# A two-layer graph aggregation: destination one-hots as weights, and the gathered groups spread over the whole layer

### Which function is being tuned?

```python
def _sage_layer(x, src, dst, deg_inv, Wl, bl, Wr):       # N = 12500 nodes, 64 features, E = 200000 edges
    agg = jax.ops.segment_sum(x[src], dst, num_segments=n) * deg_inv
    h = agg @ Wl.T + bl + x @ Wr.T
    norm = jnp.maximum(jnp.linalg.norm(h, axis=-1, keepdims=True), EPS)
    return jax.nn.relu(h / norm)
...
x = _layernorm(x + _L0_gnn_ref(...))      # two edge MLPs of 128 hidden units, before the layers
h = _sage_layer(x, src, dst, ..., Wl0, bl0, Wr0)
h = _sage_layer(h, src, dst, ..., Wl1, bl1, Wr1)
x = _layernorm(x + h)
```

### What does the change do?

In `apply` a step's destination one-hots (128 x 512) become the weights, 128 columns at a time, and the 192 columns of source rows move: four matmuls in place of two, into two PSUM banks, with nodes on the partitions. At the end of a superblock VectorE adds the three pieces (`join_pieces`), TensorE transposes the sum (`turn_whole`), and one add of 512 columns to `acc` replaces three. ScalarE's copy of the middle piece goes. The 151 real gathered groups are spread evenly over all 1,568 steps of a layer; the nine padding groups are gone, and group windows have one PSUM slot in place of two.

```diff
-TABLE = PEG + SBS * POOLG
+TABLE = GROUPS
+REST = GROUPS - PEG
+RINGS = -(-REST // POOLG)
+LATE = 20
+TURNED = 10
...
-        TAKE = [49 * m // 5 + 10 for m in range(POOLG)]
-        ADDED = [at + 2 for at in TAKE]
+        PSG = 1
+        take = [n * STEPS // REST + 10 for n in range(REST)]
+        added = [at + 4 for at in take]
...
+            def psN(i, c):
+                return bank[2 + 2 * (i % 2) + c // 2][:, c % 2 * PW:(c % 2 + 1) * PW]
...
 @block.gpsimd
-                    for i in range(SBS):
-                        for m in range(POOLG):
-                            if m == 0:
-                                pool.wait_ge(t_nidx, i + 1)
-                            pool.wait_ge(t_S, POOLG * i + (m + 1))
-                            for q in range(TILES):
-                                pool.wait_ge(t_at, BLOCKS * i + max((TILES * m + q) * BLOCKS // (TILES * POOLG) - AHEAD, 0) + 1)
...
+                    for n in range(REST):
+                        m = n % POOLG
+                        if m == 0:
+                            pool.wait_ge(t_nidx, n // POOLG + 1)
+                        if n >= POOLG:
+                            pool.wait_ge(t_S, n - POOLG + 1)
+                        for q in range(TILES):
+                            pool.wait_ge(t_at, max((TILES * n + q) * STEPS // (TILES * REST) - AHEAD, 0) + 1)
...
 @block.vector
+                    def join_pieces(i):
+                        dve.wait_ge(t_ap, BLOCKS * i + BLOCKS)
+                        if i >= 1:
+                            dve.wait_ge(t_turn, i)
+                        for half in range(2):
+                            dve.tensor_copy(whole[:, 2 * half:2 * half + 2, :], piece(i, half, 0)).then_inc(t_hm, 1)
+                        for k in (1, 2):
+                            dve.wait_ge(t_hm, 6 * i + 2 * k)
+                            for half in range(2):
+                                v = whole[:, 2 * half:2 * half + 2, :]
+                                dve.tensor_tensor(v, v, piece(i, half, k), ALU.add).then_inc(t_hm, 1)
...
-                        add_window(at, psL[i % 2][0:D, :], SPAN, i, POOLG)
-                        add_window(at, psHM[i % 2][0:D, :], SPAN, i, POOLG + 1)
-                        dve.wait_ge(t_ms, i + 2)
-                        add_window(at, midsum[:, :], SPAN, i, POOLG + 2)
+                        dve.wait_ge(t_turn, i + 1)
+                        add_window(at, psT[0:D, :], SPAN, ("dense", i))
...
 @block.scalar
-                        act.copy(midsum[:, :], psHM[i % 2][D:2 * D, :]).then_inc(t_ms, 1)
...
 @block.tensor
-                        pe.matmul(psHM[i % 2][:, :], rows16[:, j % AR, t % 2, 0:2 * D], at_dst[:, t % DR, :],
-                                  start=(b == 0), stop=(b == BLOCKS - 1))
-                        pe.matmul(psL[i % 2][:, :], rows16[:, j % AR, t % 2, 2 * D:4 * D], at_dst[:, t % DR, :],
-                                  start=(b == 0), stop=(b == BLOCKS - 1)).then_inc(t_ap, 1)
+                        for c in range(SPAN // P):
+                            last = pe.matmul(psN(i, c), at_dst[:, t % DR, c * P:(c + 1) * P], rows16[:, j % AR, t % 2, :],
+                                             start=(b == 0 and c % 2 == 0), stop=(b == BLOCKS - 1), skip_group_check=True)
+                        last.then_inc(t_ap, 1)
+
+                    def turn_whole(i):
+                        pe.wait_ge(t_hm, 6 * i + 6)
...
+                        for c in range(SPAN // P):
+                            last = pe.transpose(psT[0:D, c * P:(c + 1) * P], whole[:, c, :], ident[:, :])
+                        last.then_inc(t_turn, 1)
```

More of the change, by code:

```diff
@@ L436, in _ @@
                 dve.memset(src_i[:, GROUPS:TABLE + POOLG, :], 0)
-                dve.memset(rel[:, GROUPS:TABLE, :], -1.0e6)
                 dve.memset(meta[:, :, :, :], 0.0)
@@ L447, in _ @@
                 dve.wait_ge(s_rowt, 1)
-                dve.memset(base0[:, GROUPS:TABLE], 0.0)
                 dve.tensor_copy(base0[:, 0:GROUPS], bank[4][0:1, 0:GROUPS]).then_inc(s_turned, 1)
@@ L1320, in build @@
         length = nc.values_load(length_i[0:1, 0:1], min_val=1, max_val=GROUPS)
-        ONE_SLOT = [0, 1, 2, 3] * 2 + [0, 1]
-        SUM_SLOT = [0, 1] * 5
-        TAKE = [49 * m // 5 + 10 for m in range(POOLG)]
-        ADDED = [at + 2 for at in TAKE]
[L1328 to L1339, removed]
+        ONES = 4
+        PSG = 1
+        take = [n * STEPS // REST + 10 for n in range(REST)]
+        added = [at + 4 for at in take]
+        due = {}
+        for n in range(REST):
+            due.setdefault(min(take[n], STEPS - 1), []).append(n)
+        filled = {}
+        for n in range(REST):
+            filled.setdefault(min(added[n], STEPS - 1), []).append(n)
+        order = []
+        for t in range(STEPS):
+            if t % BLOCKS == LATE and t > BLOCKS:
+                order.append(("dense", t // BLOCKS - 1))
+            order += [("rest", n) for n in filled.get(t, [])]
+        order.append(("dense", SBS - 1))
+        after = {what: k + 1 for k, what in enumerate(order)}
         for layer in range(2):
@@ L1348, in build @@
             at_dst = tmp(f"at_dst{layer}", [P, DR, SPAN], BF16)
-            rows16 = tmp(f"rows16{layer}", [P, AR, 2, 4 * D], BF16)
+            rows16 = tmp(f"rows16{layer}", [P, AR, 2, PW], BF16)
             metaf = tmp(f"metaf{layer}", [P, BLOCKS])
-            midsum = tmp(f"midsum{layer}", [D, SPAN])
+            whole = tmp(f"whole{layer}", [P, SPAN // P, D])
             frm = (x1, h1)[layer]
@@ L1376, in build @@
             t_cp = lsem("cp")
-            t_pad = lsem("pad")
             t_src = lsem("src")
@@ L1380, in build, with piece @@
             t_ap = lsem("ap")
-            t_ms = lsem("ms")
+            t_hm = lsem("hm")
+            t_turn = lsem("turn")
             psA = bank[0:AR]
-            psHM = bank[2:4]
-            psL = bank[4:6]
+            psT = bank[7]
+            def psN(i, c):
+                return bank[2 + 2 * (i % 2) + c // 2][:, c % 2 * PW:(c % 2 + 1) * PW]
+            def piece(i, half, k):
+                return bank[2 + 2 * (i % 2) + half][:, 0:2 * PW].rearrange("p (c k d) -> p c k d", c=2, k=XPCS)[:, :, k, :]
             def psG(slot):
-                return bank[6 + slot][0:D, 0:W]
+                return bank[6][0:D, slot * W:(slot + 1) * W]
             blocks_of = frm[0:NP, :].rearrange("(b p) d -> p b d", p=P)
@@ L1414, in _ @@
                 def _(pool):
-                    for i in range(SBS):
-                        for m in range(POOLG):
-                            if m == 0:
-                                pool.wait_ge(t_nidx, i + 1)
-                            pool.wait_ge(t_S, POOLG * i + (m + 1))
-                            for q in range(TILES):
-                                pool.wait_ge(t_at, BLOCKS * i + max((TILES * m + q) * BLOCKS // (TILES * POOLG) - AHEAD, 0) + 1)
[L1422 to L1425, removed]
+                    for n in range(REST):
+                        m = n % POOLG
[5 more added lines that the diff above has]
+                            pool.wait_ge(t_at, max((TILES * n + q) * STEPS // (TILES * REST) - AHEAD, 0) + 1)
+                            pool.sem_inc(t_open, 1)
+                            pool.indirect_dma_start(
+                                out=gb1[:, m, q, :], out_offset=None, in_=frm[:, :],
+                                in_offset=bass.IndirectOffsetOnAxis(ap=nidx[:, n // POOLG % 2, m, q:q + 1], axis=0)).then_inc(t_gat[m], 16)
                 @block.vector
@@ L1430, in indices @@
                         dve.tensor_copy(nidx[:, i % 2, :, :], src_i[:, POOLG * i + PEG:POOLG * i + PEG + POOLG, :]).then_inc(t_nidx, 1)
-                    dve.sem_inc(t_acc, ADDS)
                     indices(0)
@@ L1438, in _ @@
                     dve.tensor_scalar(base[:, 0:PEG], base0[:, 0:PEG], -float(W), None, ALU.add)
-                    dve.memset(rows16[:, :, :, PW:4 * D], 0.0).then_inc(t_pad, 1)
                     for c in range(BLOCKS // XB):
@@ L1468, in places_of, with compare @@
                         dve.wait_ge(t_metaf, i + 1)
[L1470 to L1473, removed]
+                    def compare(n):
+                        if n >= ONES:
+                            dve.wait_ge(t_S, n - ONES + 1)
+                        dve.tensor_tensor(oneh[:, n % ONES, :, :], window_b,
+                                          rel[:, PEG + n, :].unsqueeze(2).to_broadcast([P, TILES, W]),
@@ L1474, in compare, with add_window, add_sums @@
                                           ALU.is_equal).then_inc(t_one, 1)
-                    def add_window(at, ps_v, width, i, n):
-                        dve.wait_ge(t_acc, ADDS * i + (n + ADDS))
+                    def add_window(at, ps_v, width, what):
+                        if after[what] > 1:
+                            dve.wait_ge(t_acc, after[what] - 1)
                         v = acc[0:D, bass.DynSlice(at, width)]
```

(60 more changed lines are left out.)

### What did one profiled run look like?

The page is one execution under the profiler, slowest core; times in us unless marked ns, Lnnn a source line. Parts: engine busy times, 40 slices in busy tenths (PEclk is TensorE's granted clock), DMA queues, the critical chain, the costliest instruction groups (busy, mean ns, idle before and its releaser), DMA issues. The chain is left out here.

```text
span 7625.5 us, 142560 instructions
## 1 busy us (share of the span) xinstructions
PE 6712.5 (88%) x40064; PEld 5245.1 (69%) x40296; DVE 4552.1 (60%) x17372; ACT 2224.3 (29%) x4883; POOL 5904.4 (77%) x4715
## 2 busy tenths in 40 slices
PE   5888998998898998998898898989799997899995
PEld 4777877777787877877787787876455555455554
DVE  5777777777777777633333333326666664666666
ACT  2222222222222222222222222225333334333334
POOL 5888888888888888888888888874688885678876
PEclk7777777777777777767766767768899997999996
DMA  5333333333333333322222222223333334333234
GB/s 133 34 34 35 34 34 35 33 35 35 34 35 34 34 35 35 33 28 28 27 27 27 28 27 27 27 24 121 82 76 73 75 74 64 79 76 75 74 75 70
DMA packets 718022, 374.05 MB, mean 49 GB/s; under 512 B 550672, under 2 KB 668197, under 8 KB 717459
## 3 DMA queue, kind: packets, MB, share of 16 engines
q0 software_dynamic: 319648, 158.18, 20.8%
q1 hardware_dynamic: 395649, 210.89, 10.8%
q10 hardware_dynamic: 2482, 2.00, 0.1%
HBM read 289.60 MB, written 81.09 MB: 49 GB/s over the span
## 5 line engine op out<-in xcount | busy, mean ns | idle before, releaser
L666 POOL DMA_INDIRECT future<-sbuf,sidx x1564 | 2487.5, 1590 | 485.3 <-issue 457.9
L652 POOL DMA_INDIRECT gbuf<-in_x_dram,gidx x1564 | 1590.7, 1017 | 484.0 <-issue 469.2
L1574 PE MATMUL bank<-at_dst,rows 128*128 128x512 bf16 x3136 | 1201.6, 383 | 13.8 <-ACT rows L1539 1.3
L1572 PE MATMUL bank<-at_dst,rows 128*128 128x512 bf16 x2904 | 1115.5, 384 | 0.0
L1539 ACT CAST rows<-bank 128x384 bf16<-128x384 f32 x1568 | 749.6, 478 | 1227.6 <-PE bank L1558 1226.8
L1423 POOL DMA_INDIRECT gb<-x,nidx x640 | 789.5, 1234 | 246.8 <-issue 142.9
L1423 POOL DMA_INDIRECT gb<-h,nidx x640 | 788.9, 1233 | 239.9 <-issue 144.8
L1461 DVE TENSOR_SCALAR at_dst<-iota,metaf 128x512 bf16<-128x512 f16 x3136 | 941.2, 352 | 3.3 <-PE bank L1574 1.6
L978 PEld LDWEIGHTS bank<-w1pe,featT 96*128 96x128 f32 x3128 | 722.6, 269 | 305.8 <-issue 305.3
L979 PE MATMUL bank<-w1px,srcT 65*128 65x128 f32 x3128 | 815.7, 354 | 0.0
L978 PE MATMUL bank<-w1pe,featT 96*128 96x128 f32 x3128 | 815.7, 354 | 0.0
(11 more groups left out here) (260 smaller groups left out, 11113.6 us busy)
## 6 DMA issues: line engine op xcount, KB each, us to landing
laneb<-lanes SPq DMA_DIRECT2D x448, 224.0 KB
gbuf<-in_x_dram,gidx POOLq DMA_INDIRECT x1564
comb<-in_edge_attr_dram SPq DMA_DIRECT2D x391, 64.0 KB
future<-sbuf,sidx POOLq DMA_INDIRECT x1564, 3.2
blkb<-blkrow SPq DMA_DIRECT2D x240, 98.0 KB
future<-zero POOLq DMA_DIRECT2D x16, 800.0 KB, 17.9
fut<-future SPq DMA_DIRECT2D x100, 125.0 KB
gb<-x,nidx POOLq DMA_INDIRECT x644, 2.9
```

The lines of the kernel that those rows point to most:

```text
L652: pool.indirect_dma_start(out=gbuf[:, b, q, :], out_offset=None, in_=x[:, :], in_offset=bass.IndirectOffsetOnAxis(ap=gidx[:, b, q:q + 1], ...
L666: pool.indirect_dma_start(out=future[q][:, :], out_offset=bass.IndirectOffsetOnAxis(ap=sidx[:, b, q:q + 1], axis=0), in_=sbuf[:, b, q, :], ...
L1572: pe.matmul(psHM[i % 2][:, :], rows16[:, j % AR, t % 2, 0:2 * D], at_dst[:, t % DR, :], start=(b == 0), stop=(b == BLOCKS - 1))
L1574: pe.matmul(psL[i % 2][:, :], rows16[:, j % AR, t % 2, 2 * D:4 * D], at_dst[:, t % DR, :], start=(b == 0), stop=(b == BLOCKS - 1)).then_in ...
```

### How fast was the old version?

| | |
|---|---|
| time, median of 3 runs | 7644.32 us (7633.04 to 7652.19) |
| span of the profiled execution | 7625.5 us |
| whole span: PE, PEld, DVE, ACT, POOL busy | 88%, 69%, 60%, 29%, 77% |
| granted TensorE clock, whole span | 0.783 |
| 6600 to 7400 us (inside the second layer's stage): PE, PEld, DVE, ACT, POOL busy | 753.09, 417.43, 529.10, 312.19, 641.81 us |
| granted TensorE clock, 6600 to 7400 us | 0.99 |
| first layer's gathers start | 5374.3 to 6365.7 us |
| second layer's gathers start | 6506.9 to 7494.0 us |
| one gather of the second layer on POOL, min / median / max | 947 / 952 / 3831 ns |
| a gather's DMA to landing, min / median / max | 2.3 / 2.9 / 12.4 us |

### Faster or slower?

Change in run time: -3.5%.

The changed kernel takes 7376.58 us (median of 4 runs, 7373.44 to 7387.49) against 7648.25 us before in the same comparison: ratio 0.9649, 95% interval 0.9629 to 0.9669. That is 272 us less where 100 us less was forecast, and it lies outside the range.

A forecast was written before the change was run, and what follows sets the result against it. GpSimd's gathers were taken to bound the kernel: 985 us a layer falls to 930, above TensorE's 770, so 110 us less for both layers, taken as 100. Likeliest 7,545 us, range 7,505 to 7,605.

The forecast's parts named there:

- GpSimd is saturated at 1.54 us a gather: Dense part of a layer: GpSimd issues gathers of 1.236 us plus 0.305 us issuing cost each, without waiting.
- It had 640 gathers a layer, 640 x 1.54 = 985 us, and keeps 151 x 4 = 604, which is 930 us: GpSimd's gathers in a layer: fewer at an unchanged price, 55 us less a layer, 110 us for both.
- If the gathers' longer cases come from sharing with VectorE, whose work stays, some of this is lost: GpSimd's long gathers: sharing with VectorE would cut the 110 us gain, so 100 us was taken.
- VectorE trades wide adds for joins, neither on the path: VectorE's changed adds, and the copy ScalarE loses, were claimed to be off the path.
- TensorE then needs some 0.49 us a step, 770 us a layer: TensorE's steps with the new matmuls: about 0.09 us saved each, leaving TensorE below GpSimd's 930 us a layer.
- The other side: TensorE, idle before group sums, drops from 2.4 to 1.2 GHz for half the steps: about 400 us net added; slower 0.07.
- The forecast direction, faster: Whole kernel: faster was given 0.86, same 0.07, slower 0.07.

### Why was the prediction wrong?

The prediction named GpSimd, which issues the gathers, as the engine that sets the time, and it counted them rightly. It had the wrong price of a gather. It forecast 7,545 us, with 7,505 to 7,605 as the range; 7,376.58 us was measured.

**The main cause of the 272 us.** In both kernels a layer lasts as long as GpSimd needs to issue its gathers. The change made them both fewer and shorter, and shorter through one number in its schedule: VectorE adds a gathered group's window four steps after TensorE's place for it, no longer two. With that number alone put back, the changed kernel took 7638.12 us, as long as the kernel before (ratio 0.9982, 0.9960 to 1.0005), and its gathers lasted 1309 and 1338 ns in place of 1120. With that place alone in the old kernel, it took 7539.73 us (ratio 0.9854, 0.9838 to 0.9871) and gathers of 1123 ns, down from 1236; TensorE, busy 596 of 600 us there, then set the time.

**How it works.** A late gather of GpSimd stops TensorE, and TensorE stops VectorE, which waits to add. VectorE then catches up in an unbroken run of compares, one every 0.26 us. Such a run holds GpSimd's next gather, up to 3.9 us in place of 0.95, so that it is late again. VectorE stood still at the adds for 607 us before, 241 us after. Gathers over 1.5 us that lie in unbroken VectorE work right behind a stop of over 1 us fell from 145 to 22, while the others rose from 55 to 98. With a wait put between compares, which then come 0.46 us apart, and the adds at the early place, no gather lasted over 1.5 us, and the first layer's mean was 971 ns where it was 1309 without that wait.

**Step by step.**

- "GpSimd is saturated at 1.54 us a gather": right, and it stayed saturated. Its idle time a gather is about 0.306 us in both kernels.
- "It had 640 gathers a layer, 640 x 1.54 = 985 us, and keeps 151 x 4 = 604, which is 930 us": this is the step that failed. The count was right; the nine padding groups a layer are worth 103 us by the difference of two kernels with the new matmuls and early adds (7741.22 with them, 7638.12 without), 110 by the forecast. The price was taken from the mean of the old kernel as if it were a constant of GpSimd, and was 1.425 us instead. That is 603 x 0.12 = 72 us a layer, 145 us in all, most of the miss of 168. The table of the kernel before had the warning: minimum 947, median 952, maximum 3831 ns. The mean of 1236 is 30% above the median. Here the excess was waiting, and it moved with the schedule.
- "If the gathers' longer cases come from sharing with VectorE, whose work stays, some of this is lost": the source was guessed rightly and the sign wrongly. VectorE's work did stay, but its order counts, not its amount: with the place of the adds alone changed, the gathers' mean went from 1236 to 1123 ns.
- "VectorE trades wide adds for joins, neither on the path": a term put at nothing. The adds of group windows, whose delay the diff also changes from two steps to four, were not looked at, and they made the difference between 7638.12 and 7376.58 us.
- "TensorE then needs some 0.49 us a step, 770 us a layer": about right. A layer of 860 us holds 159.5 / 2 = 80 us in which TensorE waits for gathers, which leaves 780.
- The other side, TensorE falling to its 1.2 GHz level for half of the steps, near 7,950 us, did not come: the granted clock is 0.98 in the changed kernel from 6600 to 7200 us, with stops of up to 5.0 us, 160 us in both layers. It was 0.92 to 0.94 in the runs whose stops came to more in total, such as the new matmuls alone (375 us). The price was also too high by its own terms: 0.37 us for half of 1,568 steps is 290 us a layer, which makes TensorE's 770 about 1,060 us against the 985 of the kernel before, or some 7,795 us in all.

**What the matmuls are worth.** They pay only once the gathers are short. With the adds four steps later and 151 groups, the old matmuls took 7503.45 us and TensorE was busy 594.63 of 600 us; the new ones took 7376.58, some 120 us less. With the adds two steps later and 160 groups, the new matmuls alone made the kernel slower (7741.22 us, ratio 1.0114, 1.0074 to 1.0153). So the parts do not add up: the place weakens the feedback, the fewer groups lower GpSimd's floor, and the matmuls lift TensorE's limit, which binds next. The forecast direction, faster, came true by luck: without the later place, which the forecast gave no part, the rest of the change gained nothing (ratio 0.9982).

**What stays open.** Not every gather that meets a run of compares is held. Take runs of 1.4 us or more. Of the gathers that started from 0.8 us before such a run to 0.4 us into it, 141 of 283 lasted over 1.5 us before, and 41 of 286 after. Of those that started later in it, 6 of 252 and 11 of 553 did. Why the beginning of a run decides was not tried, and it is no rule: with the place of the adds alone changed, 28 of the 33 gathers that started 1.0 to 1.2 us into a run were held. With the ring of destination one-hots cut from 14 to 10, the gathers were long again (1239 ns, 7526.64 us), and only 3 of 155 long ones lay right behind a stop of VectorE; what brings those about is not known. A place beyond four steps was not tried, nor what part of the gain the even spread has, apart from the smaller count. That less held time comes with less standing still of VectorE is shown by before, after and the experiments with the early adds; that the late gather starts the circle is read from the order of the waits.

### What carries over to other kernels?

When an engine is saturated by many equal instructions, compare their mean with their median. Here the difference (1236 against 952 ns) was another engine's doing: it was nearly gone (972 ns) once VectorE's compares no longer ran into one another, and a change of order on VectorE took it or gave it back. Give an engine that only follows (here VectorE) enough slack to keep working while its leader waits: two steps more were worth some 260 us in the changed kernel and 110 us in the old one, while a smaller ring, meant to even out its work, cost 150 us.

### What did the runs show of the hardware?

- VectorE's 16-bit `tensor_scalar` compares, back to back every 0.26 us, held a GpSimd indirect DMA of 0.95 us for as long as the run lasted, across nine and eight compares in the two cases shown (2.89 and 3.38 us); a held gather often ended 0.83 us after the run's end, as at 6582.46 against 6581.63. A cadence of 0.46 us let all pass (longest 1.50 us). The Trainium skill, SBUF — State Buffer, section "Who interferes with whom", states that the pair is held "for the whole instruction"; here the hold reached over a whole run of instructions, though the gather had started before it, and the measurement decides.
- Matmuls of 192 bf16 columns, each with its own 128 x 128 weights, ran five a step, in a layer whose TensorE work came to about 780 us, 0.5 us a step with the group sums in it.
- A wait of VectorE for its own preceding compare cost 0.20 us each (0.46 against 0.26 us between two), where 0.09 us was expected.
